# A chunked delta-rule layer with attention on 8 cores: the 32x32 inverse by 16x16 diagonal blocks on VectorE, joined by TensorE products, and part of the filters moved into the scan

## Chip, cores and metric

One Trainium2 chip, 8 cores, each on one batch element of 512 tokens with 128 channels; nothing is exchanged between cores. The metric is the device time in microseconds of the slowest core. All times below are in microseconds unless ns is written.

## The reference, cut to what matters

Per core (one batch element) the layer is an adaptively normalised gated delta-rule attention and then a small attention that takes the place of a feed-forward part. What the change touches is the first:

```
h = layernorm(x) * (1 + scale) + shift
q, k, v = silu(causal 4-tap convolution of h @ W.T), 4 heads of 32
beta = sigmoid(h @ Wb.T)
q, k = l2norm(q), l2norm(k);  v = v * beta;  kb = k * beta
per chunk of 32 tokens and head:
  A = strictly lower part of -(kb @ k.T);  T = inverse of (I - A)
  u = T @ v;  w = T @ kb
scan over the 16 chunks:
  u_i = u - w @ S;  out = q @ S + causal(q @ k.T) @ u_i;  S = S + k.T @ u_i
short filter: 3 taps on v;  long filter: 63 taps on v
gate = MLP(h, statistics of the four paths) -> softmax with a floor
mixed = gated sum of short, long, delta, v -> rms norm -> Wo
```

## The kernel before, in words

Each engine has one written-out queue of instructions, in order, joined by semaphores. Tokens lie in 4 tiles of 128 (t), each with 4 chunks of 32 (TC = 4, NC = 16 chunks, NP = 8 chunk pairs). Channels or (head, position in chunk) lie on the 128 partitions, so that a 32x32 matrix per chunk and head is 32 partitions by 32 columns, and four heads are done side by side by 32x32 products of TensorE.

Before the scan: LayerNorm statistics, modulation, transposes, then k. The first half of k (256 tokens) is one product, and its taps are summed on VectorE (L1234); the second half has its taps folded into four weight matrices wtap (L1229, L537). Products k k^T per chunk (L546), beta by a 512-column product with weights repeated over 32 columns (L550) and a transpose (L1254), squares of k on ScalarE and their sums on VectorE (L1243). They give dk and A (L1268). The inverse X of I - A is then built on VectorE for all chunks and heads at once, the chunk on the partitions: a transpose (L1271), a first level (L290 to L293) for blocks of 2, `level` for blocks of 4 (L303 to L312), `triangular_level` for 8 (L327 to L342) and the last join of the two 16-blocks (L1284 to L1305); two transposes bring it back as TI (L1308, L1309). `inverse_ready` follows.

Meanwhile TensorE's queue does the tapped products of v and q (L527), windows of v for the long filter (L564), the long filter in four quarters (L577: 256 small products, two instructions each counted apart), the modulation rows (L619), the short filter (L584), sums (L593), k q^T (L605), and the hidden layer of the gate for the parts known so far (L598, L613). ScalarE copies what they leave in PSUM. GpSimd makes the weights with taps, the right sides RR (L1166, L1169) and one subtraction (L1172).

Then `make_wu(p)` gives W and U of a pair of chunks (L644), ScalarE copies them (L1009), and the scan takes 16 steps: `scan_w` (L662, L665), VectorE's u (L1321), `scan_u` (L671, L676), VectorE's S (L1329). Products that serve only to keep TensorE occupied (`keep`, L504, counts in KEPT) stand between. Everything that belongs to a tile (gate, mixing, output projection, second norm, q/k/v of the second attention) is a stage that every engine runs at half step 2*TC*(t+1) + LAGS[name][t] (`at_half`, L357). After the stages the second attention is computed.

Of the kernel before, what the change touches and what calls it, by code (L numbers as in the profile page):

```python
# [9 lines left out]
ALU = mybir.AluOpType  # L10
ACT = mybir.ActivationFunctionType
AX = mybir.AxisListType.X
# [7 lines left out]
C = 32  # L20
# [37 lines left out]
    gate_exp=(3, 7, 6, 9),  # L58
    gate_shares=(6, 6, 5, 9),
    mix_terms=(7, 7, 6, 10),  # L60
    square_mixed=(5, 8, 12, 11),
    mix_squares=(8, 8, 8, 11),
    mixed_rms=(9, 9, 12, 15),
    mix_norm=(9, 9, 10, 11),
# [3 lines left out]
    second_rstd=(13, 11, 14, 16),  # L68
    second_norm_end=(13, 12, 14, 15),
    third_stats=(13, 12, 16, 15),  # L70
    third_rstd=(15, 14, 17, 19),
    third_norm=(14, 13, 17, 16),
    turn=(15, 14, 17, 17),
    scale_normed=(15, 16, 18, 22),
    project=(16, 15, 18, 18),
    project_v=(18, 19, 21, 21),
    split0=(16, 18, 22, 29),
    take_v=(21, 24, 24, 31),
    rest1=(16, 17, 19, 20),
    split1=(19, 20, 23, 30),  # L80
    rest2=(20, 20, 21, 21),
    stack_low=(None, 20, 22, 22),
    stack_q=(None, 20, 23, 27),
    stack_high=(None, 22, 22, 40),
    take_q=(None, 21, 24, 24),
    take_low=(None, 24, 30, 41),
    take_high=(None, 24, 27, 60))
# [7 lines left out]
WARM = (11, 1, 2)  # L95

WIN_BANKS = (1, 2, 5, 6)
# [5 lines left out]
KEPT = {0: (5, 0, 0), 1: (2, 0, 1), 2: (1, 5, 2), 3: (2, 2, 0), 4: (0, 1, 2), 6: (0, 1, 1), 7: (1, 3, 3), 8: (0, 1, 6), 9: (3, 0, 0),  # L103
        10: (1, 0, 2), 11: (0, 11, 1), 12: (0, 2, 0), 13: (1, 2, 0), 14: (4, 4, 3), 15: (1, 0, 4), 16: (0, 4, 0), 17: (0, 2, 1),
        18: (2, 0, 2), 19: (0, 2, 5), 20: (0, 0, 1), 21: (2, 3, 5), 23: (5, 0, 3), 24: (4, 0, 2), 25: (1, 1, 0), 26: (0, 1, 0)}

FILLED = {name: n + 1 for n, name in enumerate(("onesb", "constants", "v", "mean_sq", "st", "vaug", "mm"))}
WU_FIRST = 3
TC = NC // NT

# [11 lines left out]
SECOND, N_SECOND = columns([("wq", D), ("wv", D), ("wbeta", D), ("before", C), ("causal", C), ("half", 2), ("fir_short", SHORT), ("mean_of", C)])  # L122
# [20 lines left out]
def build(nc, a, out):  # L143
    with ExitStack() as ctx:
# [70 lines left out]
        kC, qC, bC = sb("kC", T), sb("qC", T), sb("bC", T)  # L215
# [6 lines left out]
        sqk = sqq = sb("sqk", T)  # L222
# [3 lines left out]
        prod, Wt, RS = sb("prod", 2048), sb("Wt", 256), sb("RS", HALF // 2 * C)  # L226
        TI = sb("TI", 2 * T)
# [21 lines left out]
        h2a, h2, base, outb, xnT = bC, sb("h2", T), sb("base", T), xh, sb("xnT", T)  # L249
# [3 lines left out]
        taps_row = qk_rest[:, 0:TAPS * D]  # L253
# [28 lines left out]
        def first_level(dve, steps):  # L282

            n, pair = C // 4, 4 * (C + 1)
# [10 lines left out]
        def level(dve, steps, b, between=lambda: None):  # L295
            n, pair = C // (2 * b), 2 * b * (C + 1)
# [17 lines left out]
        def triangular_level(dve, steps, b):  # L314

            n, m, pair = C // (2 * b), b // 2, 2 * b * (C + 1)
            w4 = Wt[:, 0:n * b * b].rearrange("p (a i k) -> p a i k", a=n, i=b)

            def products(at, i, j, k):
                return prod[:, at:at + n * i * j * k].rearrange("p (a i j k) -> p a i j k", a=n, i=i, j=j)  # L320

            short5, long5 = products(0, m, b, m), products(n * m * b * m, m, b, b)
            for x, i_0, k in ((short5, 0, m), (long5, m, b)):
                for q in range(n):
                    right = xview(q * pair + b * (C + 1) + i_0, [[1, m], [0, b], [C, k]])
                    low = xview(q * pair + b, [[0, m], [C, b], [1, k]])
                    i = dve.tensor_tensor(x[:, q], right, low, ALU.mult)  # L327
                done = steps.did(i)
# [109 lines left out]
        with nc.Block() as block:  # L438
# [34 lines left out]
            def _(pe):  # L473
# [83 lines left out]
                for g, b in enumerate(WIN_BANKS):  # L557
                    if b == 5:
                        pe.wait_ge(s("beta_taken"), 1)
# [1115 lines left out]
```

## Time and profile before

| | us |
|---|---|
| two timed runs | 118.75, 124.87 (median 121.81) |
| the profiled execution | 116.51 |
| its span on the slowest core | 114.7 |
| spans of the 8 cores | 113.5 to 114.7 |

The profile is one execution; its span goes from the first to the last instruction of the slowest core. Engines: PE is TensorE, PEld its weight load, DVE VectorE, ACT ScalarE, POOL GpSimd, SP the DMA queue's engine. Busy time of one engine beside another's does not add up to the span; what counts is which one a stage ends on. An fp32 product is two MATMUL instructions in the counts.

### The profile page before, as it was taken

How to read it: one execution, taken by the hardware profiler on the slowest of the kernel's cores; microseconds unless marked ns; L12 is line 12 of the kernel's file. 1: busy time of each engine (PE TensorE's matmuls, PEld its weight loads, DVE VectorE, ACT ScalarE, POOL GpSimd, SP SyncE). 2: the span in 40 equal slices, each digit the busy share in tenths (PEclk: the TensorE clock that was granted, in tenths of full speed). 3: DMA queues.
4: the chain of work that ended last, by engine and by line, in shares of the span. 5: the costliest groups of instructions: out<-in, count | busy, mean ns of one | idle time of the engine just before them, and what ended most of it. 6: DMA issues, size and time to landing. Idle time of an engine off the chain costs nothing.

```text
span 114.7 us, 4459 instructions; the slowest of 8 cores (113.5 to 114.7 us)
## 1 busy us (share of the span) xinstructions
PE 103.5 (90%) x1867; PEld 64.4 (56%) x1868; DVE 88.6 (77%) x346; ACT 58.4 (51%) x140; POOL 20.0 (17%) x38
## 2 busy tenths in 40 slices
PE   5988997999999999998979999996989996899991
PEld 2445645554544665754745764695658573626770
DVE  1477799999999476679989889978799989831751
ACT  3182405468360132851962694598514442599940
POOL 8015712000313992000000000000004800000000
PEclk9999999999999999999999999999999999999999
DMA  2999999960000200000000113230000000000011
GB/s 37 226 157 206 257 209 388 322 253 5 6 6 6 91 6 6 6 3 6 3 6 0 25 27 91 64 79 3 0 0 0 6 0 0 0 0 6 0 49 49
DMA packets 5493, 7.46 MB, mean 65 GB/s; under 512 B 3473, under 2 KB 4449, under 8 KB 5218
## 3 DMA queue, kind: packets, MB, share of 16 engines
q1 hardware_dynamic: 5328, 7.04, 24.0%
q8 instruction: 15, 0.25, 0.9%
q10 hardware_dynamic: 146, 0.13, 0.4%
q14 instruction: 4, 0.03, 0.1%
HBM read 6.52 MB, written 0.66 MB: 63 GB/s over the span
## 4 chain that ended last, share of the span: by engine, by line
PE 43%; DVE 34%; ACT 9%; issue 6%; DMA 3%; POOL 2%; DVEq 0%; ACTq 0%; POOLq 0%
PE psum L504 11%; DVE mx_tile L1463 4%; DMA c_and_x<-in_c_and_x 3%; PE psum L852 3%; PE psum L671 2%; PE psum L878 2%; PE psum L748 2%; PE psum L886 2%; PE psum L613 2%; DVE early L1271 2%; PE psum L644 2%; PE psum L662 2%; PE psum L799 2%; DVE prod L327 1%; DVE kF L1234 1%
## 5 line engine op out<-in xcount | busy, mean ns | idle before, releaser
L504 PE MATMUL psum<-onesb 128*128 128x384 bf16 x124 | 26.0, 328 | 0.9 <-ACT early L1077 0.9
L504 PEld LDWEIGHTS psum<-onesb 128*128 128x128 bf16 x124 | 10.6, 97 | 6.3 <-issue 1.0
L1463 DVE TENSOR_REDUCE mx_tile<-psum 128x2 f32<-128x512 f32 (+4 forms) x16 | 10.0, 648 | 0.3 <-PE psum L799 0.3
L1191 POOL TENSOR_TENSOR base<-h,fourth 128x512 f32<-128x512 f32 x1 | 1.3, 1267 | 44.1 <-DVE h L1430 44.1
L371 ACT ACT_TABLE_LOAD x6 | 7.7, 1283 | 2.0 <-DVE qk_rest L1200 1.9
L1121 ACT ACTIVATE shared<-psum 128x512 f32<-128x512 f32 (+1 forms) x16 | 8.0, 568 | 1.1 <-remote 0.8
L527 PE MATMUL psum<-hT,early 128*128 128x512 f32 (+3 forms) x16 | 7.3, 598 | 0.0
L1009 ACT ACTIVATE WU<-psum 128x128 f32<-128x128 f32 x8 | 2.2, 275 | 9.9 <-PE psum L644 9.9
L748 PE MATMUL psum<-parts,picks 128*96 128x128 bf16 x93 | 6.2, 219 | 0.1
L748 PEld LDWEIGHTS psum<-parts,picks 128*96 128x96 bf16 x93 | 5.8, 123 | 0.5 <-issue 0.3
L799 PE MATMUL psum<-early 96*128 96x128 bf16 (+3 forms) x41 | 5.6, 245 | 0.4 <-DVE mx_tile L1463 0.2
L483 PE MATMUL psum<-onesb 128*128 128x384 bf16 x14 | 4.5, 482 | 1.2 <-POOL onesb L1137 1.2
L671 PE MATMUL psum<-uC,kC 32*32 32x32 f32 x120 | 4.0, 202 | 1.6 <-DVE uC L1321 1.5
L368 ACT ACT_TABLE_LOAD x4 | 5.1, 1283 | 0.1
L671 PEld LDWEIGHTS psum<-uC,kC 32*32 32x32 f32 x120 | 2.3, 102 | 4.4 <-DVE uC L1321 3.1
L527 PEld LDWEIGHTS psum<-hT,early 128*128 128x128 f32 x16 | 2.9, 190 | 2.9 <-issue 2.9
L662 PEld LDWEIGHTS psum<-S,WU 32*32 32x32 f32 x120 | 2.3, 102 | 3.9 <-DVE S L1329 1.6
L577 PEld LDWEIGHTS psum<-shared 96*32 96x32 f32 x256 | 2.8, 118 | 3.0 <-issue 3.0
L1050 ACT ACTIVATE xnT<-psum,fourth 128x128 f32<-128x128 f32 x4 | 1.8, 458 | 5.1 <-PE psum L718 5.1
L852 PE MATMUL psum<-early 128*128 128x128 bf16 (+3 forms) x31 | 4.3, 264 | 0.1
L662 PE MATMUL psum<-S,WU 32*32 32x32 f32 x120 | 4.0, 201 | 0.2 <-DVE S L1326 0.2
L1329 DVE TENSOR_TENSOR S<-S,psum 128x32 f32<-128x32 f32 x14 | 2.5, 181 | 2.0 <-PE psum L671 1.9
(273 smaller groups left out, 255.3 us busy)
## 6 DMA issues: line engine op xcount, KB each, us to landing
shared<-in_toep SPq DMA_DIRECT2D x1, 1536.0 KB, 15.2
fourth<-in_fourth SPq DMA_DIRECT2D x1, 1098.0 KB, 20.1
third<-in_third SPq DMA_DIRECT2D x1, 838.0 KB, 17.4
picks<-in_picks SPq DMA_DIRECT2D x1, 576.0 KB, 18.2
early<-in_taps SPq DMA_DIRECT2D x2, 256.0 KB, 8.0
early<-qk_slots SPq DMA_DIRECT2D x2, 192.0 KB, 3.8
picks<-in_picks SPq DMA_DIRECT2D x1, 288.0 KB, 17.4
first<-in_first SPq DMA_DIRECT2D x1, 258.0 KB, 4.3
```

The lines of the kernel that those rows point to most:

```text
L368: act.preload_act_table_set("gelu_and_others")
L371: act.preload_act_table_set("natural_log_exp_and_others")
L483: pe.matmul(bank[4][:, P:], onesb[:, 0:P], onesb[:], start=True, stop=True)
L504: pe.matmul(bank[to][:, P:], onesb[:, 0:P], onesb[:], start=False, stop=True, skip_group_check=True)
L527: m = pe.matmul(to[:, d:], wtap4[:, k, TAPS - 1 - d, :], hT[:, 0:T - d], start=d == 0, stop=d == TAPS - 1)
L662: m = pe.matmul(wS(c)[heads[h]], wu[heads[h], c, 0, :], chunk(S, c - 1)[heads[h]], start=True, stop=True)
L671: m = pe.matmul(ku(c)[heads[h]], chunk(kC, c)[heads[h]], chunk(uC, c)[heads[h]], start=True, stop=True)
L748: m = pe.matmul(to[:, h % LOWER], pick(z, r, h), parts5[:, t, r, z], start=r == 0, stop=r == 2)
L799: ins = pe.matmul(bank[MAX_BANKS[i]][:, keys * m:keys * m + keys], qst[0:ROWS, h, P * tq:P * tq + P], kst[0:ROWS, h, first_key:first_key + ...
L852: m = pe.matmul(bank[b][:, c0:c0 + P * QT[h]], kst[:, h, P * kt:P * kt + P], qst[:, h, 0:P * QT[h]], start=True, stop=True)
L1121: act.activation(pT3[:, kt, c_0:c_1], bank[b][:, 0:c_1 - c_0], ACT.Exp).then_inc(s("exp_ready"), 1)
L1463: dve.tensor_reduce(mx3[:, t - 1, ns[0]:ns[-1] + 1], bank[MAX_BANKS[i]][:, 0:keys * len(ns)].rearrange("p (m k) -> p m k", k=keys), AX, AL ...
```

## The change

- k: both halves are one product each with the plain weight (the second one three columns wider), scaled on ScalarE, and both have their three other taps summed on VectorE. The spreading of k's taps, its DMA and the folded weights of k go.
- beta: for each chunk and head a product with one column, straight into the layout wanted; norms: squares of k on ScalarE in the layout of k, summed by products with a column of ones. The transpose and the two reduces on VectorE go. br moves to GpSimd.
- inverse: VectorE inverts only the two 16x16 diagonal blocks of each chunk, side by side on partitions (levels 2, 4, 8 with half as many blocks), and gives TI = diag(X1, X2). The lower left block of the join is left to TensorE: `make_yg(p)` makes Y = TI' R for both right sides and G = I + (low TI), and `make_wu` multiplies G with Y. `low` is a masked copy of A by ScalarE.
- order: q's taps go before the windows; the long filter, modulation rows and two thirds of the short filter go behind the first two `make_yg`, the rest of the short filter, the hidden products, the flat sums and the flat hidden products into scan steps 0 to 4 (LATE, LATE_ACT). ScalarE takes YG behind the windows, modulation rows and long filter.
- keeping products: none in steps 0 to 6, other counts after (103 where there were 99), up to 10 more between the last scores; 16 at the start for 11. Many LAGS change by 1 to 4.

```diff
-    long_stats=(-1, -5, -6, -6),
+    long_stats=(-8, -6, -6, -6),
-    delta_stats=(1, 1, 0, 2),
-    hidden=(2, 2, 1, 4),
-    gelu=(1, 5, 3, 5),
+    delta_stats=(0, 1, 0, 3),
+    hidden=(1, 2, 2, 4),
+    gelu=(1, 2, 4, 6),
...
-WARM = (11, 1, 2)
-WIN_BANKS = (1, 2, 5, 6)
+WARM = (16, 2, 1, 1, 0)
+WIN_BANKS = (1, 2, 3, 0)
...
+KEPT_LAST = (0, 2, 3, 3, 2)
+LATE = {-3: ("windows0", "windows1", "windows2", "windows3",), -1: ("long0", "long1", "long2", "long3", "mod", "short0", "short1",),
+        0: ("short2",), 1: ("hidden0",), 5: ("hidden1",), 7: ("sums",), 13: ("flat",)}
+LATE_ACT = {-2: ("windows0", "windows1", "windows2", "windows3", "vsq", "mod", "long",), 0: ("short",), 3: ("consts",), 4: ("sums",)}
...
         def level(dve, steps, b, between=lambda: None):
-            n, pair = C // (2 * b), 2 * b * (C + 1)
+            n, pair = HALF // (2 * b), 2 * b * (C + 1)
...
-                pe.wait_ge(s("wtap1_ready"), 1)
-                for d in range(TAPS):
-                    m = pe.matmul(bank[3][:, 0:HT], wtap4[:, 1, BACK - d, :], hT[:, HT - d:T - d], start=d == 0, stop=d == BACK)
-                m.then_inc(s("k_made"), 1)
+                pe.matmul(bank[3][:, 0:HT + BACK], w_of[1], hT[:, HT - BACK:], start=True, stop=True).then_inc(s("k_made"), 1)
+                pe.wait_ge(s("second_loaded"), 16)
+                for c in range(NC):
+                    for h in range(H):
+                        m = pe.matmul(bank[5][heads[h], c:c + 1], chunk(hT, c), second[:, w + h:w + h + 1], start=True, stop=True)
...
+                for n in range(2):
+                    pe.wait_ge(s("k_squared"), n + 1)
+                    for c in range(NC // 2 * n, NC // 2 * (n + 1)):
+                        for h in range(H):
+                            m = pe.matmul(bank[0][heads[h], HALF + c:HALF + c + 1], chunk(ksq, c)[heads[h]], ones[heads[h], 0:1], start=True, stop=True)
+                    m.then_inc(s("k_summed"), 1)
...
+                def make_yg(p):
+                    if p >= 2:
+                        pe.wait_ge(s("U_ready"), p - 1)
+                    for c in (2 * p, 2 * p + 1):
+                        for h in range(H):
+                            pe.matmul(yg_bank(p)[heads[h], 2 * C * (c % 2):2 * C * (c % 2) + 2 * C], chunk(TI, c)[heads[h]], rr[heads[h], c], start=True, stop=True)
+                    for h in range(H):
+                        pe.matmul(yg_bank(p)[heads[h], 4 * C:], second[heads[h], eyes:eyes + C], second[heads[h], eyes:eyes + 2 * C], start=True, stop=True)
+                    for c in (2 * p, 2 * p + 1):
+                        for h in range(H):
+                            m = pe.matmul(yg_bank(p)[heads[h], 4 * C + C * (c % 2):4 * C + C * (c % 2) + C], chunk(low, c)[heads[h]], chunk(TI, c)[heads[h]],
+                                          start=False, stop=True, skip_group_check=True)
+                    m.then_inc(s("yg_made"), 1)
...
-                            scaled, inverse = rr[heads[h], c, of_u, :], chunk(TI, c)[heads[h]]
-                            m = pe.matmul(wu_bank(p)[heads[h], i, of_u, :], *((inverse, scaled) if of_u else (scaled, inverse)), start=True, stop=True)
+                            y = yg[heads[h], p, 2 * C * i + C * of_u:2 * C * i + C * of_u + C]
+                            g = yg[heads[h], p, 4 * C + C * i:4 * C + C * i + C]
+                            m = pe.matmul(wu_bank(p)[heads[h], i, of_u, :], *((g, y) if of_u else (y, g)), start=True, stop=True)
...
+                make_yg(0)
+                make_yg(1)
+                run_late(-1)
                 make_wu(0)
...
+                run_late(-2)
+                take_yg(0)
+                take_yg(1)
                 take_wu(0)
...
-                triangular_level(dve, steps, 8)
...
+                level(dve, steps, 4)
+                level(dve, steps, 8, chunk_v)
+                for k in range(2):
+                    i = dve.tensor_scalar(view(prod, HALF * k, [[C, HALF], [1, HALF]]), xview(0, [[1, HALF], [C, HALF]]), half[:, k:k + 1], None, ALU.mult)
+                steps.link(i)
+                dve.transpose(view(TI, 0, [[1, HALF], [HALF, 2], [C, NC]]), view(prod, 0, [[C, HALF], [1, C]])).then_inc(s("inverse_ready"), 1)
```

## Rows read from the trace of the kernel before

**Rows 1.** The page, part 1: busy us, share of the span and instructions of each engine.
```profile
PE 103.5 (90%) x1867; PEld 64.4 (56%) x1868; DVE 88.6 (77%) x346; ACT 58.4 (51%) x140; POOL 20.0 (17%) x38
```

**Rows 2.** Stages: us, busy of each engine, granted clock, DMA share, GB/s.
```profile
31.00:37.20 6.20, 5.96 (x206) 3.00 (x206) 6.13 (x8) 1.78 (x3) 1.62 (x3) 1.00 0.02 5
...
46.00:76.00 30.00, 27.78 (x544) 18.45 (x535) 25.79 (x157) 19.01 (x44) 0.00 (x0) 1.00 0.13 29
```

**Rows 3.** The chain that ended last, ahead of the scan: start, us, what.
```profile
30.17 1.05 POOL RR L1169
31.22 2.73 issue
33.99 1.28 POOL hm L1172
35.31 1.98 PE psum L613 x4
...
37.95 0.92 PE psum L504 x5
```

**Rows 4.** VectorE in order of time: start, us, line, operation, forms, idle before.
```profile
9.63 1.51 DVE L1234 SCALAR_TENSOR_TENSOR kF<-psum,first,kF 128x255 f32<-128x255 f32 x3 [0.36 <-ACT kF L963]
...
15.93 0.69 DVE L1268 TENSOR_TENSOR A<-kk,dk 128x512 f32<-128x512 f32 x1
16.66 1.94 DVE L1271 STREAM_TRANSPOSE early<-A 128x1024 f32<-128x1024 f32 x1
...
18.81 0.19 DVE L290 TENSOR_TENSOR Wt<-early 128x16 f32<-128x16 f32 x1
...
19.68 0.80 DVE L303 TENSOR_TENSOR prod<-early 128x64 f32<-128x64 f32 x4
...
20.86 0.70 DVE L1276 STREAM_TRANSPOSE paths<-vP 128x512 f32<-128x512 f32 x1
...
22.11 0.42 DVE L312 TENSOR_REDUCE early<-prod 128x64 f32<-128x256 f32 x1
...
27.35 0.33 DVE L1284 TENSOR_SCALAR RS<-early,second 128x128 f32<-128x128 f32 x1
...
34.72 0.68 DVE L1305 TENSOR_REDUCE RS<-prod 128x64 f32<-128x512 f32 x1
...
36.40 0.59 DVE L1309 STREAM_TRANSPOSE TI<-RS 128x256 f32<-128x256 f32 x1
...
38.07 0.18 DVE L1318 COPY uC<-WU 128x32 f32<-128x32 f32 x1 [0.56 <-ACT WU L1009]
```

**Rows 5.** The tile early: duration in ns min/median/max, starts, forms.
```profile
L327 DVE TENSOR_TENSOR prod<-early x4: 366/482/590, 22.6 to 23.7; 128x128 f32<-128x128 f32 x2, 128x256 f32<-128x256 f32 x2
```

**Rows 6.** TensorE in order of time, same columns.
```profile
11.65 0.75 PE L546 MATMUL psum<-kF 32*32 32x32 f32 x64 [0.27 <-ACT kF L965]
...
14.07 3.69 PE L527 MATMUL psum<-hT,early 128*128 128x512 f32 x8
...
23.77 0.83 PE L577 MATMUL psum<-shared 96*32 96x16 f32 x64
...
37.23 0.26 PE L644 MATMUL psum<-TI,RR 32*32 32x32 f32 x8
...
38.80 0.26 PE L671 MATMUL psum<-uC,kC 32*32 32x32 f32 x8
...
49.53 0.26 PE L671 MATMUL psum<-uC,kC 32*32 32x32 f32 x8
```

**Rows 7.** ScalarE in order of time, same columns.
```profile
19.20 2.05 ACT L978 ACTIVATE shared<-psum 96x512 f32<-96x512 f32 x4 [0.81 <-PE psum L564]
23.88 0.65 ACT L980 ACTIVATE qF<-psum 128x512 f32<-128x512 f32 x1 [2.62 <-PE psum L527]
24.55 1.28 ACT L371 ACT_TABLE_LOAD   x1
...
37.76 0.28 ACT L1009 ACTIVATE WU<-psum 128x128 f32<-128x128 f32 x1 [3.85 <-PE psum L644]
```

More of the change, by code:

```diff
@@ L623, in _ @@
-                long_filter(1)
-                short_filter((1, 2))
-                long_filter(2)
+                late = {}
+                for n in range(4):
+                    late[f"windows{n}"] = partial(windows, n)
+                    late[f"long{n}"] = partial(long_filter, n)
+                for d in range(SHORT):
+                    late[f"short{d}"] = partial(short_filter, (d,))
+                for k in range(2):
+                    late[f"hidden{k}"] = partial(hidden_h, k)
@@ L626, in _, with run_late @@
+                late.update(mod=modulation_rows, sums=flat_sums, flat=hidden_flat)
+                def run_late(at):
+                    for name in LATE.get(at, ()):
+                        late[name]()
+                run_late(-3)
                 pe.wait_ge(s("q_ready"), 1)
-                hidden_h(0)
-                long_filter(3)
-                flat_sums()
                 kq(0)
-                hidden_h(1)
                 kq(1)
-                hidden_flat()
+                run_late(-2)
@@ L831, in _ @@
                     keep(step, 2)
+                    run_late(3 * step + 2)
                 def turn_maxima(g):
@@ L916, in _ @@
                     scores(i)
+                    for _ in range(KEPT_LAST[i - EARLY]):
+                        pe.matmul(bank[1][:, P:], onesb[:, 0:P], onesb[:], start=False, stop=True, skip_group_check=True)
                 turn_maxima(0)
@@ new lines, in _ @@
+                for n in range(2):
+                    act.wait_ge(s("k_summed_taps"), n + 1)
+                    act.activation(kF[:, HT * n:HT * n + HT], kF[:, HT * n:HT * n + HT], ACT.Silu).then_inc(s("k_ready"), 1)
+                    act.wait_ge(s("k_ready"), n + 1)
+                    act.activation(ksq[:, HT * n:HT * n + HT], kF[:, HT * n:HT * n + HT], ACT.Square).then_inc(s("k_squared"), 1)
+                act.wait_ge(s("beta_made"), 1)
+                act.activation(beta[:], bank[5][:, 0:NC], ACT.Tanh, scale=0.5).then_inc(s("beta_tanh"), 1)
@@ new lines, in take_sums @@
+                def take_sums():
+                    act.wait_ge(s("flat_sums_made"), 1)
+                    act.activation(stF, bank[0], ACT.Copy)
+                    act.wait_ge(s("filled"), FILLED["mean_sq"])
+                    act.activation(mean_sq[2 * C:4 * C], bank[0][0:2 * C], ACT.Square).then_inc(s("flat_sums_taken"), 1)
+                late = {f"windows{g}": partial(take_windows, g) for g in range(NT)}
+                late.update(vsq=square_v, mod=take_mod_rows, consts=gate_constants, short=take_short, long=take_long, sums=take_sums)
@@ L1269, in _ @@
                 dve.wait_ge(s("A_ready"), 1)
[L1270 to L1272 removed]
+                steps.link(dve.transpose(view(early, 2 * TAPS * 3 * D, [[C, HALF], [1, C]]), view(A, 0, [[1, HALF], [HALF, 2], [C, NC]])))
+                left, right = (xview(HALF * k, [[C, HALF], [1, HALF]]) for k in range(2))
+                steps.link(dve.scalar_tensor_tensor(left, right, half[:, 1:2], left, ALU.mult, ALU.add))
+                steps.link(dve.memset(X[:, 0:HALF * C:C + 1], 1.0))
                 first_level(dve, steps)
```

320 lines of the change are left out of this document (136 added, 184 removed).

## The prediction, made before the change was run

> **What bounds the kernel now.** The page's busy times come first: TensorE 90%, VectorE 77% of the span [rows 1]. TensorE's share includes products made only to keep it running, so it is no bound by itself, and I read the stages instead. In the 6.2 us before the scan, VectorE and TensorE are both full at the granted clock of 1.00 (2.4 GHz); in the 30 us from 46 us on VectorE has 25.8 us of work [rows 2]. The chain of waits then shows what ends last before the scan: not the inverse alone. It leaves VectorE at RR on GpSimd, goes through issue time on TensorE, the subtraction hm on GpSimd and the two flat hidden products of L613 (four instructions), and only then reaches the first W/U products [rows 3]. VectorE's order of instructions gives the other branch: A is there at 16.62, the inverse (L1271 to L1309) ends at 36.99 [rows 4]. So two branches arrive within 0.4 us: 20.4 us of VectorE, and the filters, modulation and gate products on TensorE. Taking away one of them moves the start of the scan only down to what the other leaves.
>
> **Up to A.** The taps memset, DMA, one spreading product and the VectorE multiply of wtap go. The second half of k now needs what the first needs: a scaled copy and three tap sums on VectorE, 1.51 us for three [rows 4]. They run from about 11.15 to 12.65, so the second Silu ends near 13.1, 1.2 us later than now; its kk products (64 instructions, 0.75 us, [rows 6]) end near 14.0. The 512-column beta product and a VectorE transpose go, also two reduces. In their place come 64 one-column products for beta and 64 for the norms, two instructions each. The trace has none of one column and this pattern; the nearest rows have 16 columns (the long filter, 64 instructions in 0.83 us, 0.75 without the tail of the last: 11.7 ns each) and 32 columns (kk, about the same pace) [rows 6]. Each set is then 128 x 11.7 ns = 1.5 us; bounds 0.8 us (if a column were nearly free) and 3 us (double). Beta has cover: it follows the second k product, from about 9.3 to 10.8, and kk waits for Silu until 11.65 [rows 6]; by the slow bound 0.8 us of it would show. The norms are on the path: 14.0 to 15.4, then three short VectorE steps (0.65 us) and A, 0.69. A is there at 16.85, against 16.62: a loss of 0.2 us, bounds -0.5 and +1.7.
> The row above says 11.7 ns per instruction at full clock. The Trainium skill (TensorEngine Tiling (Array Packing), "Instruction Overhead") says that a matmul of one column takes as long as one of 60; worked out at 2.4 GHz that is an estimate of 25 ns and 3.2 us per set, with A 1.8 us later. The rule speaks against this part; it is rival (c) below.
>
> **The inverse on VectorE.** From 16.9: a transpose of 512 strided elements instead of 1024 (1.94 us for these; half, rounded up since the first-level pieces were strided too: 1.05); joining the halves, like one tap sum, 0.5; memset 0.1; first level four steps of 0.22, as now; level 4 with two blocks for four: products 0.4 + 0.3, two reduces of 0.3 and their links, 1.4 [rows 4]. Level 8 with one block: products of 512 elements, the first strided. The rows give 0.37 for 128 and 0.59 for 256 such elements [rows 5], so 1.0; the second 0.7; two reduces at 0.68; V's transpose, moved here, 0.63 net; with links 3.8. Then two masked copies of 256 (128 take 0.33, so 0.47 each) and a transpose of 512 with strides on both sides, a little over the first, 1.1. Sum 9.9: inverse ready at 26.8 instead of 36.99. Everything from level 16 on (the row sums and 1024-element products) is gone; it was the bulk of the saving of 10.2 us.
>
> **What is late next.** TensorE, and ScalarE with it. V and q taps follow the norms: 15.4, 2 x 3.4 us, q made at 22.5 (eight instructions of 512 columns 3.69 with the tail, 3.4 without, so 0.85 a product of two [rows 6]). ScalarE: q Silu 0.65 to 23.2, table load 1.28, four window copies 2.05 [rows 7], the last at 26.5. GpSimd's RR for v, after V's transpose at 23.3, ends before 25: hidden. The extra table loads and the Ln/Exp of the norms lie between tanh (13.7) and v made (19.0), hidden; uncovered they'd cost 2.6 us. TensorE does windows and kq until about 25.6, waits for the inverse, and then, because of the order of the queue, does before the W/U products: two YG sets (each 2 x 4 products of 64 columns, four of 64, 2 x 4 of 32; at the pace of L577 and 64 columns taking 107 ns a set of four, 0.45 us each), the long filter, 4 x 0.75 = 3.0, the modulation product, 0.85. That is 31.65. The first short filter waits for ScalarE's copies of the modulation rows: until 32.8. Two short filters 1.7: 34.5. From the first W/U product to the first copy into uC now takes 37.23 to 38.07, 0.84 us (ScalarE's WU copy between, [rows 4, 6, 7]). First uC at 35.35: gain 2.7 us out of the 10.2 won on VectorE.
>
> **What is given back in the scan.** Moved here: one short filter, two hidden_h products, each 0.85; the flat sums 1.0 (four such products side by side, estimated a little over one); the two flat hidden products 1.7; six YG sets 2.7: 8.0 us on TensorE in steps 0 to 5. Taken away: the 25 keeping products of steps 0 to 6, at 0.92 us for five [rows 3] 4.5 us. By steps (time of scan_u's first product; now 38.80 for step 0 and 49.53 for step 6 [rows 6]): step 0 at 35.85, behind short2; hidden0 and YG put step 1 at 37.9, hidden1 puts step 2 at 39.9, the flat sums put step 3 at 41.95. The flat sums are made at 41.6, ScalarE copies and squares (1.2), GpSimd subtracts (1.28 [rows 3]): 44.15. TensorE's queue meets `hidden_flat` behind step 4, near 43.8, and waits; two products 1.7, the hidden product for tile 0 0.45: 46.35. So step 5 is at 46.85. Behind ScalarE's gelu (0.65) and table load (1.28 [rows 7]), which can start only then, stands the copy of YG 7; make_wu(7) waits for it in front of scan_u(6): 49.15, a gain of 0.4 us, and step 7 starts some 0.5 us earlier. The bounds: 2.5 us if the three waits overlap better than that, -1.5 us if each queue is behind by one table load.
>
> **After step 6** the work is the same and VectorE-bound, 25.8 of 30 us [rows 2]; it passes the gain on. Half the LAGS change by 1 to 4; they only exchange places in four queues. The trace has no row for an exchange: VectorE's idle time in the 30 us, 4.2 us, bounds a gain, 3 us is kept for it, and two missed places of a table load, 2.6 us, the loss. I take 0, since only order moves. Keeping products after step 6 rise from 99 to 113, 2.3 us of TensorE, ten of them beside the last maxima on VectorE; nothing to 1 us. Long_stats(0) moves on VectorE from step 3 to step 0, where it stands before scan_state(0) while TensorE is busy with short2: nothing.
>
> **Sum.** The profiled execution took 116.51 us with a span of 114.7, so 1.8 us lie around it. Minus 0.5: 116.0, factor 0.996. The runs shown are 118.75 and 124.87, median 121.81; the profiled one is nearer the lower, so I put the factor on 118.75: 118.2. About 2% is what a measurement of this kernel can tell from no change.
>
> **Rivals.** (a) The scan start's gain survives. If ScalarE and GpSimd are ready before TensorE meets hidden_flat, or the changed places of tiles 1 to 3 win back VectorE idle time, 2.7 us to 5 us remain: 112 to 113.8 profiled, or 114 to 116 by the runs. For it: the keeping products leave the first steps, and VectorE loses some 10 us of work altogether. Against it: TensorE's list above. Chance 0.32.
> (b) TensorE's clock falls. Now it is 1.00 in every stage [rows 2], with gaps of under 1 us. In the change it waits near 25.6 to 26.8 and again near 31.7 to 32.8, without keeping products, and what follows is wholly on the chain. At 1.2 GHz the stretch 26.8 to 34.5, some 6.6 us of products, would cost up to as much again, 3 to 6 us: 119 to 122 profiled, 121 to 124 by the runs. It decides from the point where half of that stretch runs at the lower level (3.3 us). Chance 0.15.
> (c) One-column products are not cheap: by the slow bound a set takes 3 us, A comes 1.7 us later, and the chain from the inverse on with it: 117.7, or 119.7 to 120. Chance 0.08; the 16- and 32-column rows have one pace, which speaks for an issue-bound price. By its rule the Trainium skill's page TensorEngine Tiling (Array Packing) would give this case.
> (d) The diagonal blocks do what they say but ScalarE, with YG copies of 0.35 us and the gelu tables, holds more steps than 6: steps 4 to 7 later by 1 to 3 us, 117 to 119.
>
> **How the numbers follow.** My case 0.38, (a) 0.32, (b) 0.15, (c) 0.08, (d) 0.07. A little of my case, with its gain bound of 2.5 us, also passes the 2%: faster by over 2% 0.36. Slower by over 2% are (b), most of (d), some of (c): 0.21. Within 2%: 0.43. The likeliest case alone is 116 to 120. The range, 113.5 to 121.5, reaches into (a) and (b) and leaves out their ends.
>
> **What would show it.** A at 16.9; the inverse's last transpose ending near 26.8; L1271's successor near 1.05 us; the one-column products at 11 to 12 ns each; TensorE without work for about 1 us before short0; first uC at 35.4; a wait of TensorE on hm near 44; scan_u(6) at 49.2; the granted clock at 1.00 between 25 and 35 us. I am wrong if the clock falls there, if step 6 keeps more than 2 us, or if the stretch from step 7 to the end differs from 65 us by more than 1.5 us.

## The result and the profile after

The changed kernel takes 143.2 to 146.7 us in 11 runs, median 144.88, against 121.69 (116.85 to 126.64, 10 runs) for the kernel before: a ratio of 1.227, 95% interval 1.218 to 1.237. It is 23% slower where 0.4% faster was forecast. The profiled execution took 143.91 us with a span of 142.1, so 27.4 us more span than before. (The kernel before, and several kernels below, also have disturbed executions some 6% longer; the ratios use undisturbed ones on both sides.)

From the page of the changed kernel, TensorE's busy share, the granted clock and the DMA share in 40 slices of 3.55 us.

```profile
PE   6992070999745579987798997999978899999993
...
PEclk9997555589995555999969999999999999999999
DMA  4899999100200000000000000013400000000001
```

TensorE is nearly without work in slices 4, 5 and 7, and its clock is at half (5 in tenths: 1.2 GHz) in slices 5 to 8 and again in 13 to 16, about 43 to 57 us. Before it was 1.00 in both stages of [rows 2], and on the mean of the whole span. The chain of waits has these pieces of issue time ahead of the scan (start, us, what):

```profile
11.89 6.75 issue
...
21.18 3.65 issue
...
38.10 2.18 issue
...
41.92 1.81 issue
...
45.64 2.09 issue
```

"Issue" is time in which an engine waits for nothing that the profile shows. Before, the chain had one such piece of 2.73 us ahead of the scan, beside work of other engines [rows 3]; now five pieces of 1.8 to 6.75 us, 16.5 us together, lie on it. VectorE, which needs the products, is busy for only 0.56 of the first 6.7 us (stages below). TensorE in order of time shows where exactly they begin and end:

```profile
8.98 1.25 PE L515 MATMUL psum<-second,hT 128*32 128x1 f32 x128
...
11.18 0.72 PE L524 MATMUL psum<-kF 32*32 32x32 f32 x61 [0.68 <-ACT kF L980]
18.64 0.31 PE L524 MATMUL psum<-kF 32*32 32x32 f32 x3 [6.75 <-issue]
18.89 0.50 PE L461 MATMUL psum<-onesb 128*128 128x384 bf16 x1
19.31 1.08 PE L524 MATMUL psum<-kF 32*32 32x32 f32 x64
20.19 0.99 PE L531 MATMUL psum<-ones,ksq 32*32 32x1 f32 x60
24.84 1.12 PE L531 MATMUL psum<-ones,ksq 32*32 32x1 f32 x68 [3.65 <-issue]
25.89 8.84 PE L501 MATMUL psum<-hT,early 128*128 128x512 f32 x16
...
40.99 0.93 PE L558 MATMUL psum<-shared 96*32 96x16 f32 x74
43.73 1.91 PE L558 MATMUL psum<-shared 96*32 96x16 f32 x128 [1.81 <-issue]
47.73 0.94 PE L558 MATMUL psum<-shared 96*32 96x16 f32 x54 [2.09 <-issue]
...
51.73 3.75 PE L568 MATMUL psum<-vP,fir_diag 128*128 128x512 f32 x4 [1.05 <-ACT modR L1011]
```

Count the products between the holes, each MATMUL record with its weight load as two instructions. From 18.64: 3 + 1 + 64 + 60 = 128 MATMULs, 256 instructions, then the hole of 3.65 us. Between the two holes of the long filter (from 43.73) again 128 MATMULs. Counted from the start, the trace has 443 instructions of TensorE before the first hole (220 MATMULs, 220 weight loads and 3 waits for semaphores), then 699, 1211, 1467 and 1723: always 443 plus a multiple of 256. These five numbers are the same on all eight cores. The hole doesn't fall on an operation or a wait; it falls inside a row of equal products, on a number. TensorE has run out of instructions.

The trace also shows instructions arrive, in packets of 16 KB on a queue of their own. The packets that start at 16.14, 22.29, 37.45, 41.40 and 45.38 us take 0.9 to 1.35 us each, and one of the five holes ends 1.2 to 1.5 us after each has landed. The queue's line for 37.0 to 46.4 us (packets, MB, share):

```profile
q8 instruction: 3, 0.05, 2.2%
```

The stages, as in [rows 2] (columns: us, busy time of TensorE, its weight loads, VectorE, ScalarE, GpSimd; granted clock, DMA share, GB/s):

```profile
11.90:18.60 6.70, 0.00 (x0) 0.00 (x0) 0.56 (x2) 2.19 (x4) 1.87 (x5) 0.53 0.96 239
18.60:26.00 7.40, 3.71 (x197) 3.22 (x197) 1.28 (x4) 0.00 (x0) 0.00 (x0) 0.50 0.92 339
...
76.50:142.00 65.50, 59.36 (x823) 39.44 (x809) 50.72 (x220) 36.64 (x93) 3.79 (x3) 1.00 0.07 18
```

From 11.9 to 18.6 us TensorE has no instruction at all, and the DMA share is 0.96. In the last row 65.5 us of span hold the 823 MATMULs after scan step 6; before, the stretch from step 6 (49.53, [rows 6]) to the end was 65.2 us. All but some 0.4 us of the loss of 27.4 us lies ahead of that. VectorE, the rows that answer to [rows 4]:

```profile
26.71 0.69 DVE L1307 TENSOR_TENSOR A<-kk,dk 128x512 f32<-128x512 f32 x1
27.44 1.06 DVE L1309 STREAM_TRANSPOSE early<-A 128x512 f32<-128x512 f32 x1
...
31.57 1.06 DVE L310 TENSOR_TENSOR prod<-early 128x512 f32<-128x512 f32 x1
...
36.15 1.06 DVE L1324 STREAM_TRANSPOSE TI<-prod 128x512 f32<-128x512 f32 x1
...
56.44 0.18 DVE L1333 COPY uC<-WU 128x32 f32<-128x32 f32 x1 [18.01 <-ACT WU L1048]
```

The inverse itself does what was said: from A ready (27.40) to the last transpose's end (37.21) 9.8 us, for 9.9 forecast and 20.4 before. But A comes 10.6 us later than forecast, and the first copy into uC stands at 56.44, for 38.07 before.

### The profile page after: what moved, and what is told of

The parts are those of the page before. It is cut to its first block, busy times and chain, and to the rows that moved or that the text cites. A ratio compares the mean times of both kernels' runs of the same rounds, so it can differ in the third digit from the quotient of the medians.

```text
span 142.1 us, 5574 instructions; the slowest of 8 cores (139.5 to 142.1 us)
## 1 busy us (share of the span) xinstructions
PE 113.8 (80%) x2429; PEld 73.3 (52%) x2429; DVE 77.5 (55%) x323; ACT 64.2 (45%) x152; POOL 20.9 (15%) x40
## 4 chain that ended last, share of the span: by engine, by line
PE 61%; DVE 16%; issue 16%; ACT 3%; DMA 2%; DVEq 0%; ACTq 0%
PE psum L501 6%; PE psum L482 6%; PE psum L568 4%; PE psum L754 3%; PE psum L558 3%; DMA c_and_x<-in_c_and_x 2%; PE psum L604 2%; DVE mx_tile L1478 2%; PE psum L865 2%; PE psum L668 2%; PE psum L891 2%; PE psum L677 2%; PE psum L693 2%; PE psum L805 2%; PE psum L899 2%
## 5 line engine op out<-in xcount | busy, mean ns | idle before, releaser
L482 PE MATMUL psum<-onesb 128*128 128x384 bf16 x103 | 20.9, 327 | 0.8 <-ACT early L1116 0.8
L482 PEld LDWEIGHTS psum<-onesb 128*128 128x128 bf16 x103 | 9.1, 97 | 5.4 <-issue 0.9
L1336 DVE TENSOR_TENSOR uC<-WU,psum 128x32 f32<-128x32 f32 x15 | 2.7, 178 | 11.7 <-PE psum L668 11.7
L501 PE MATMUL psum<-hT,early 128*128 128x512 f32 (+3 forms) x16 | 8.8, 714 | 0.0
L524 PE MATMUL psum<-kF 32*32 32x32 f32 x128 | 2.1, 217 | 7.4 <-issue 6.7
L461 PE MATMUL psum<-onesb 128*128 128x384 bf16 x20 | 6.2, 470 | 1.2 <-POOL onesb L1183 1.2
L558 PE MATMUL psum<-shared 96*32 96x16 f32 x256 | 3.8, 213 | 3.9 <-issue 3.9
L524 PEld LDWEIGHTS psum<-kF 32*32 32x32 f32 x128 | 1.7, 128 | 8.1 <-issue 7.2
L1221 POOL TENSOR_TENSOR hm<-hm 128x512 f32<-128x512 f32 x1 | 1.3, 1262 | 31.6 <-ACT hm L1033 31.6
L568 PE MATMUL psum<-vP,fir_diag 128*128 128x512 f32 x6 | 5.1, 974 | 1.1 <-ACT modR L1011 1.1
L501 PEld LDWEIGHTS psum<-hT,early 128*128 128x128 f32 x16 | 3.6, 233 | 4.4 <-issue 4.4
## 6 DMA issues: line engine op xcount, KB each, us to landing
shared<-in_toep SPq DMA_DIRECT2D x1, 1536.0 KB, 16.5
picks<-in_picks SPq DMA_DIRECT2D x1, 288.0 KB, 17.5
```

What stands on the lines that cost most here:

```text
L461: pe.matmul(bank[4][:, P:], onesb[:, 0:P], onesb[:], start=True, stop=True)
L482: pe.matmul(bank[to][:, P:], onesb[:, 0:P], onesb[:], start=False, stop=True, skip_group_check=True)
L501: m = pe.matmul(to[:, d:], wtap4[:, k, TAPS - 1 - d, :], hT[:, 0:T - d], start=d == 0, stop=d == TAPS - 1)
L524: m = pe.matmul(half_bank(6, n)[heads[h], C * c:C * c + C], k_chunk[heads[h]], k_chunk[heads[h]], start=True, stop=True)
L558: m = pe.matmul(bank[1][heads[h], NC * j:NC * j + NC], toep[0:WIN, C * ch:C * ch + C], win[0:WIN, ch:ch + D * (NC - 1) + 1:D], start=True, ...
L568: m = pe.matmul(bank[0], fir_diag[:, D * d:D * d + D], vP[:, PAD - d:PAD - d + T], start=d == 0, stop=d == SHORT - 1)
```

## The experiments

Each experiment has its expectation, as written down before the run. Two theories ran against each other: that TensorE lacks instructions, which come in blocks and late while the loads run (supply), and that the small products or the clock carry a price of their own. Times are those of the profiled executions, the kernel before beside them.

**1. The small products alone, in the kernel before.** The same products with other columns of the weights, and the wide beta product then overwrites what they wrote.

```diff
+                pe.wait_ge(s("second_loaded"), 16)
+                w = SECOND["wbeta"].start
+                for c in range(NC):
+                    for h in range(H):
+                        pe.matmul(bank[5][heads[h], c:c + 1], chunk(hT, c), second[:, w + DH * h:w + DH * h + 1], start=True, stop=True)
```

> The kernel before with 64 one-column products of beta added ahead of kk (256 instructions with their weight loads); their results are overwritten by the 512-column beta product, so nothing of the computation changes. Theory 1 (supply of instructions): TensorE has 443 instructions at hand at the start and gets more in blocks of 256, late while the transfers of the load phase run. Without the addition it reaches number 443 near 23 us, with it near 12.4 us, in kk of the first half; so a gap of 4 to 7 us with no releaser stands there, the clock falls to about 0.5 in it, and the span grows by 8 to 15 us. Theory 2 (price of a small product): 128 instructions of 11.7 ns, mostly under the wait for k: plus 0 to 1 us, at most 2.

127.42 us; before 116.80 beside it, so plus 10.6. TensorE:

```profile
10.45 1.25 PE L544 MATMUL psum<-second,hT 128*32 128x1 f32 x128
11.62 0.69 PE L551 MATMUL psum<-kF 32*32 32x32 f32 x57
19.62 0.33 PE L551 MATMUL psum<-kF 32*32 32x32 f32 x7 [7.31 <-issue]
...
22.89 5.03 PE L527 MATMUL psum<-hT,early 128*128 128x512 f32 x8
```

The 128 MATMULs take 1.25 us, less than the 1.5 forecast. Then kk stops 7 of its 64 MATMULs short, after instruction 443 again, for 7.31 us (4 to 7 expected), and the tap products of v take 5.03 us for 3.69 [rows 6] since the clock fell to 0.5 in the hole. Supply predicts the place and about the size; a price of the products predicts neither.

**2. The same time of TensorE in few instructions.** Eight keeping products (16 instructions) at that place.

```diff
+                warm(8)
```

> Control for the added one-column products: the kernel before with eight keeping products of 384 columns (16 instructions, 1.3 us of TensorE, as long as the 256 small instructions took) at the same place. Theory 1 (supply): 16 more instructions move number 443 by almost nothing: no gap in kk, span plus 0 to 1 us. Theory 2 (TensorE's time at that place is what counts): a gain or loss like that of the small products, plus 8 us or more.

118.09 against 117.19, plus 0.9, no hole before 17 us, clock 1.00 there. What counts is the number of instructions, not the time they take.

**3. The same 256 instructions after the loads**, near 26 us.

```diff
                 short_filter((0,))
+                w = SECOND["wbeta"].start
+                for c in range(NC):
+                    for h in range(H):
+                        pe.matmul(bank[5][heads[h], c:c + 1], chunk(hT, c), second[:, w + DH * h:w + DH * h + 1], start=True, stop=True)
                 long_filter(1)
```

> The kernel before with the same 64 one-column products (256 instructions, results overwritten), but near 26 us, behind the first short filter tap, when the loads are done, instead of ahead of kk. Theory 1 (supply, worse under the loads): blocks now come every 3.5 to 4 us, so 256 more instructions cost TensorE up to one block, 1 to 3 us of gap or none, in a branch that ends together with VectorE's inverse: plus 1 to 4 us for the 8 to 11 of the early place. Theory 2 (a fixed price of the products): the same 8 to 11 us here.

120.66 us against 116.8 to 118.4 for the kernel before on the same chip: plus 2.3 to 3.8, about a third of the early place. The two stages ahead of the scan:

```profile
24.00:31.00 7.00, 6.47 (x252) 3.71 (x245) 6.86 (x15) 4.35 (x13) 1.05 (x1) 1.00 0.16 61
31.00:37.20 6.20, 5.91 (x249) 3.33 (x237) 5.57 (x8) 2.34 (x5) 1.74 (x2) 1.00 0.03 5
```

TensorE holds its clock on this core and shows three shorter holes, 0.47 us after instruction 699, 0.29 after 1211 and 0.92 after 1467; the first copy into uC is at 40.81 for 38.07. So the same instructions cost 10.6 us while the loads run and about 3 us after (single executions).

**4. The changed kernel with its one-column products undone**: beta by the 512-column product and a transpose, squares and sums as before; 508 instructions fewer.

```diff
-                for c in range(NC):
-                    for h in range(H):
-                        m = pe.matmul(bank[5][heads[h], c:c + 1], chunk(hT, c), second[:, w + h:w + h + 1], start=True, stop=True)
-                m.then_inc(s("beta_made"), 1)
+                pe.matmul(bank[5], second[:, SECOND["wbeta"]], hT[:], start=True, stop=True).then_inc(s("beta_made"), 1)
...
-                            m = pe.matmul(bank[0][heads[h], HALF + c:HALF + c + 1], chunk(ksq, c)[heads[h]], ones[heads[h], 0:1], start=True, stop=True)
```

> The changed kernel with beta and the norms made as before (512-column product, transpose and two reduces on VectorE): 508 fewer instructions of TensorE ahead of the inverse, everything else as changed. Theory 1: number 443 is reached only in kq, when the loads are done; the gaps of 6.75 and 3.65 us go, and with them the half clock of v's and q's tap products: A near 16 us for 26.7, profiled time 144 down to 128 to 132. The gaps inside the long filter stay. Theory 2: the one-column products cost 2 x 1.2 us less 1.5 us of VectorE work: 142 to 144.

129.82 us, minus 14.1 on the changed kernel: half of the loss from this part alone. A is ready at 15.66 for 27.40, the inverse at 25.45, 11.5 us before the kernel before has it. But the scan still starts at 42.55, 4.5 us later than before. TensorE:

```profile
12.69 7.11 PE L501 MATMUL psum<-hT,early 128*128 128x512 f32 x16
...
21.48 1.29 PE L586 MATMUL psum<-qF,kF 32*32 32x32 f32 x128
25.51 0.65 PE L621 MATMUL psum<-RR,TI 32*32 32x64 f32 x16 [2.74 <-DVE TI L1321]
...
30.34 1.91 PE L548 MATMUL psum<-shared 96*32 96x16 f32 x128 [1.07 <-issue]
34.06 0.95 PE L548 MATMUL psum<-shared 96*32 96x16 f32 x56 [1.82 <-issue]
```

The tap products run at full clock. Then come kq (128 MATMULs in 1.3 us) and a wait for the inverse until 25.5; then the YG sets and the four quarters of the long filter in a row are stopped at 26.37, 29.26 and 32.25 for 0.51, 1.07 and 1.82 us, with the clock at half until 42 (3.7 us for two short filter taps that took 2.0). So long rows of small products run dry after the loads too. The clock needs no hole to fall: on this core it is at half from 24.5 us, inside the wait for the inverse. On five of the eight cores TensorE waits 2.6 to 2.7 us there and the clock falls in that wait or at its end; on the other three it waits 0.9 us and the clock falls near 30 us, behind holes.

**5. The order alone**: the filter quarters between 512-column products, same instructions.

```diff
-        -1: ("long0", "long1", "long2", "long3", "mod", "short0", "short1",)
+        -1: ("long0", "mod", "long1", "short0", "long2", "short1", "long3",)
```

> The changed kernel with the queue order long0, mod, long1, short0, long2, short1, long3 in place of long0 to long3, mod, short0, short1; same instructions. Theory 1: the 512-column products between the quarters give the next block time to arrive; the gaps of 1.8 and 2.1 us in the long filter shrink or go, minus 2 to 5 us with the clock. Theory 2: no change beyond 1 us.

140.27, minus 3.6. The holes at 1467 and 1723 are gone; the one at 1211, ahead of the filter, stays at 2.45 us. The kernel before had the quarters spread like this (L571 to L628).

**6 and 7. Is it the loads that delay the blocks?** First the last 2.1 MB held back until A is ready, then all 5.4 MB until the first half of k is ready (11.1 us).

```diff
+                sp.wait_ge(s("A_ready"), 1)
                 sp.dma_start(fourth[:], a["fourth"])
```

> The changed kernel with the loads of fourth, narrow and the two picks (2.1 MB of the 5.5 MB) issued only once A is ready. Theory 1a (blocks wait behind other transfers): the gap of 6.75 us shrinks to 3 to 5 us and the one of 3.65 to 1 to 3 us, total 135 to 140. Theory 1b (a block takes its 4 us anyhow): the gaps stay, total within 1 us of 144.

```diff
+                sp.wait_ge(s("k_ready"), 1)
                 sp.dma_start(toep[0:WIN, :], a["toep"])
```

> The changed kernel with all large loads (the long filter's matrix, third, fourth, narrow, picks: 5.4 MB) issued only when the first half of k is ready at 11.1 us. Theory 1a (the block of instructions waits behind the transfers of the load phase): the block asked for near 9.6 us is there by 13 to 14 us, the gap of 6.75 us shrinks to 1 to 3 us. Theory 1b (a block takes 9 us in this phase for another reason): the gap stays over 6 us. The next block meets the full load and stays late in both.

The first gives 141.65 (135 to 140 expected): holes of 6.18 (expected 3 to 5, missed) and 0.91 us for 6.75 and 3.65. On the eight cores they are 5.4 to 6.2 and 0.9 to 1.5, for 5.9 to 7.3 and 3.4 to 3.9 in the changed kernel: the second shrank, the first hardly. The second gives 143.29, but look at the holes:

```profile
10.88 0.77 PE L525 MATMUL psum<-kF 32*32 32x32 f32 x61 [0.68 <-ACT kF L981]
12.84 0.32 PE L525 MATMUL psum<-kF 32*32 32x32 f32 x3 [1.19 <-issue]
...
22.05 1.12 PE L532 MATMUL psum<-ones,ksq 32*32 32x1 f32 x68 [6.66 <-issue]
```

The first has shrunk from 6.75 to 1.19 us, and the second has grown from 3.65 to 6.66, as it now meets the full load (on the eight cores 0.9 to 1.2 and 6.4 to 7.8 us). The queues show the block itself as one packet of 16 KB on a queue of its own. In the changed kernel there is none among the 143 packets from 9.5 to 16 us; it comes at 16.1:

```profile
DMA packets 143, 1.55 MB, mean 239 GB/s; under 512 B 16, under 2 KB 16, under 8 KB 53
...
q1 hardware_dynamic: 143, 1.55, 104.8%
```

```profile
q8 instruction: 1, 0.02, 26.3%
```

With the loads held back it is there at 10.2:

```profile
q8 instruction: 1, 0.02, 12.2%
```

So a block that comes under the loads comes late. In the kernel before the first one is late too, its packet starts at 17.61 us, but there instruction 443 is only reached at 24. Moving the loads moves the hole with it; with a second burst of small products close behind, there was no gain in total.

**8 and 9. The scan.** The changed kernel has no keeping products in steps 0 to 6, and 20 products more per step. In the kernel before, first without the one, then also with products of YG's form into columns that nobody reads.

```diff
-KEPT = {0: (5, 0, 0), 1: (2, 0, 1), 2: (1, 5, 2), 3: (2, 2, 0), 4: (0, 1, 2), 6: (0, 1, 1), 7: (1, 3, 3), 8: (0, 1, 6), 9: (3, 0, 0),
+KEPT = {7: (1, 3, 3), 8: (0, 1, 6), 9: (3, 0, 0),
...
```

> The kernel before without the 25 keeping products of scan steps 0 to 6, as the change has it. All theories: within 1.5 us of 116.8, faster if the keeping products stood in the way, slower if the clock falls (then the granted clock in the scan is under 1.00). It is the base for the next one.

```diff
+                    if step < NP - 2:
+                        extra(step)
```

`extra` issues for one pair 4 + 4 products of 64 columns (TI by rr), 4 more of 64, and 4 + 4 of 32 (kC by TI), all 32x32, as make_yg does.

> The kernel before without the keeping products of steps 0 to 6 and with 20 products of YG's form (80 instructions, 0.45 us of TensorE) behind each of steps 0 to 5, into columns that nobody reads; the computation is as before. Theory 1 (supply): a step then takes 208 instructions, and at 256 per 3.5 to 4 us it lasts 2.8 to 3.2 us for some 1.5: steps 1 to 6 grow by 5 to 9 us in all, with gaps that no releaser explains. Theory 2 (TensorE's busy time): 6 x 0.45 = 2.7 us at most, less what hides in waits.

120.01 and 123.67, for 117.19 before: plus 2.8, then 3.7 more. The stage from 43 to 49 us without, and then with the extra products, and the chain of the latter:

```profile
43.00:49.00 6.00, 4.46 (x153) 3.58 (x153) 3.31 (x26) 3.12 (x8) 0.55 (x1) 0.50 0.01 3
```

```profile
43.00:49.00 6.00, 3.77 (x216) 3.24 (x206) 3.66 (x27) 1.70 (x6) 0.60 (x1) 0.62 0.02 5
```

```profile
40.65 1.78 issue
...
44.11 1.78 issue
```

The first number was missed (at most 1.5 us expected), but its cause was named, the clock. Without the keeping products the first three steps last 1.3 us each, for 1.4 to 2.5 before, and in spite of a hole of 1.05 us after instruction 1723 this kernel reaches scan_u of step 6 at 48.37, 1.2 us ahead. But its clock is at 0.50 from 42.0 to 59.0 us, from ahead of that hole on, and behind step 6 it needs 69.7 us for 65.2. This is the slowest core; the other seven have spans of 115.0 to 115.8, for 113.4 to 115.4 on the cores of the kernel before.

With the extra products, the holes after 1723 and 1979 are 1.78 us each, and one of 0.74 follows after 2235. From step 0 to step 6 the scan takes 17.2 us for 10.2 without them: 7.0 more, 4.3 of them these holes (on the eight cores 16.8 to 17.4, for 9.4 to 12.1). Theory 1 said 5 to 9 for these steps and theory 2 at most 2.7, so the steps speak for supply. The total grows by only 3.7, as less of the time behind step 6 is spent at half clock (6.0 us for 10.6).

**10. The three cuts together**, with the identity of G added by one 128-row product for four 32-row ones.

```diff
-                    for h in range(H):
-                        pe.matmul(yg_bank(p)[heads[h], 4 * C:], second[heads[h], eyes:eyes + C], second[heads[h], eyes:eyes + 2 * C], start=True, stop=True)
+                    pe.matmul(yg_bank(p)[:, 4 * C:], ident, second[:, eyes:eyes + 2 * C], start=True, stop=True)
```

> The changed kernel with the three cuts together: beta and norms as before, the filter quarters between 512-column products, and the identity of G added by one 128-row product for four 32-row ones (96 instructions fewer in the scan, same sums). Theory 1 (supply): minus the 14 us of the first, minus 3 of the second, minus 1 to 2 of the third: 124 to 127, still above 117, since six steps of the scan keep 196 instructions each, over the 256 per 3.5 to 4 us that arrive. Theory 2 (the gains do not add, as the clock is what they share): 128 or more.

126.64, 128.26, 128.26 and 128.18 us in four runs, the first one profiled: three of four at theory 2's number (128 or more), and all far from what was needed. The cuts don't add, and the clock is one reason. No hole of over 1.2 us is left ahead of the scan, but on six of the eight cores TensorE waits 2.6 to 2.9 us for the inverse, and the clock falls in this wait or within 2.3 us behind it. Cores 0 and 3 wait 0.9 and 1.0 us and keep it. The stretch from 26 to 38 us on core 3, then on core 4, the slowest:

```profile
26.00:38.00 12.00, 10.36 (x388) 6.34 (x388) 1.31 (x10) 2.76 (x8) 0.00 (x0) 1.00 0.11 28
```

```profile
26.00:38.00 12.00, 11.60 (x258) 6.46 (x250) 0.03 (x1) 0.87 (x2) 0.00 (x0) 0.50 0.09 27
```

The scan starts at 36.85 and 37.18 on the two cores that keep the clock and at 37.95 to 41.08 on the six others; in the kernel before it starts at 37.1 to 38.1.

The run also shows the scan when blocks come in time. The first four steps still last 2.6 to 2.9 us (on core 4 scan_u at 41.93, 44.73, 47.59, 50.33) at full clock, for 1.4 to 2.5 before. On core 3 steps 0 to 6 take 17.5 us for 10.7, more than the 6.1 us that its span of 120.8 is over the 114.7 before. One step's YG and what follows:

```profile
44.94 0.41 PE L621 MATMUL psum<-RR,TI 32*32 32x64 f32 x16
45.27 0.43 PE L623 MATMUL psum<-second,first 128*128 128x64 f32 x2
45.64 0.33 PE L626 MATMUL psum<-TI,low 32*32 32x32 f32 x16
45.89 1.12 PE L579 MATMUL psum<-hT,third 128*128 128x512 f32 x2
```

Y 0.33, the identity 0.37, low 0.25 us until the next may start: 0.95 us for a YG that was put at 0.45. In the changed kernel, where all of it is 32x32, it is 0.57 (57.76 to 58.33). The single wide product between 32x32 ones costs more than the 12 instructions it saves.

**11 and 12. The new k path alone, in the kernel before**: both halves with the taps on VectorE, no folded weights, beta ahead of kk, no one-column products. Then the same with more keeping products ahead of the two halves of kk. First the product in place of wtap's, then the change from the one kernel to the other:

```diff
-                for d in range(TAPS):
-                    m = pe.matmul(bank[3][:, 0:HT], wtap4[:, 1, BACK - d, :], hT[:, HT - d:T - d], start=d == 0, stop=d == BACK)
-                m.then_inc(s("k_made"), 1)
+                pe.matmul(bank[3][:, 0:HT + BACK], w_of[1], hT[:, HT - BACK:], start=True, stop=True).then_inc(s("k_made"), 1)
```

```diff
                 pe.matmul(bank[5], second[:, SECOND["wbeta"]], hT[:], start=True, stop=True).then_inc(s("beta_made"), 1)
-                warm(1)
+                warm(6)
...
-                        warm(1)
+                        warm(3)
```

> The kernel before with the change's first part alone, and without its one-column products: both halves of k with the taps on VectorE, no folded weights for k, beta's 512-column product ahead of kk. A is ready 1 us earlier (14.97 to 15.93 between the two kernels that show it) and TensorE has 10 instructions less. If VectorE's inverse is what the scan waits for: minus 0.5 to 1.0 us (0.992 to 0.996). If the filters' branch on TensorE or its supply of instructions binds: no change within 0.3%.

> The kernel before with the change's k part as in the run on that part, and keeping products where TensorE stood for 1.1 us ahead of kk: six for one behind beta, three for one behind the first kk. If that gap is why the clock fell to half in v's tap products (5.4 us for 3.7) and so why the part was 1.5% slower: the clock stays at 1.00, the filters' branch starts 0.6 us earlier than before, and the kernel is 0.3 to 1 us faster than before (0.992 to 0.998). If the clock falls from something else: again 1.01 to 1.02.

The first: ratio 1.015 (1.005 to 1.025), slower. A is ready 0.36 us earlier (16.26; 1 us was expected), the inverse 0.26 earlier, and the scan starts 1.05 us later. TensorE has no work from 10.24 to 11.34; the clock falls, and v's tap products take

```profile
13.46 5.39 PE L523 MATMUL psum<-hT,early 128*128 128x512 f32 x8
```

for 3.69 [rows 6]. The gap is 1.1 us on all eight cores, and the clock falls behind it on four of them: there the scan starts 2.2 to 2.4 us after the inverse is ready, on the other four 0.9 us. With the gap filled the granted clock stays at 1.00 in this stage on all eight, uC is first written at 37.75 (0.3 us earlier), and the ratio is 1.002 (0.998 to 1.006; 0.992 to 0.998 was expected): no difference. That fits two branches that end together ahead of the scan, but VectorE's was only 0.1 us shorter here. The stronger sign is experiment 10: on core 3 the inverse is ready at 26.0 and the scan starts at 37.2 all the same.

## Why the prediction was wrong

**The step that failed** is in "Up to A": "Each set is then 128 x 11.7 ns = 1.5 us". As TensorE's time it was on the high side (beta's 128 MATMULs took 1.25 us). It priced the products by their duration and left out that each is two instructions (a MATMUL and its weight load) which have to arrive. The kernel before has some 70 instructions of TensorE ahead of kk, the changed one some 320; so instruction 443 comes at 11.9 us, under the loads, and not near 24 us as before. No rival had it. The YG sets, put at 0.45 us each in the same way, ran into it again in the scan (experiment 9). The Trainium skill (Runtime: NRT & Kernel Launch, "Instruction fetch mechanics") says that instructions come in blocks of 256 by a DMA queue of the sequencer's own; the holes at 443 + 256 n agree. It also says that crossing a block's boundary is mostly hidden; here it was hidden before and cost up to 7.3 us where a block was used up in under 4 us or asked for under the loads.

**Point by point.**
- A at 16.85: measured 27.40. The excess of 10.6 us is the two holes, 6.75 + 3.65 = 10.4.
- The inverse in 9.9 us: 9.8. The pieces held too: the transpose 1.06 (1.05), level 8's first product 1.06 (1.0), the last transpose 1.06 (1.1), the two masked copies 0.81 (0.94).
- First uC at 35.35: 56.44, so 21.1 us late. Five holes are 16.5 us. The rest is the half clock: 8.84 us for taps put at 6.8 with a tail of 0.3 (1.7), 2.08 for a modulation product of 1.1 (1.0), 3.75 for two short filter taps of 2.0 (1.8). Together 21.0; this is an account of sizes; no run divides holes and clock. (The forecast's own terms give 31.55 where it has 31.65; that is of no weight.)
- A wait of TensorE of about 1 us for the modulation rows: 1.05 us, right.
- scan_u of step 6 at 49.15: 76.55. Another 6.3 us are lost in the scan. Holes of 0.26, 0.68 and 1.20 us are seen, and 3.3 us, at half clock, for the flat products put at 1.7. The wait on hm that was forecast there isn't seen: these products follow the YG set at once (69.87). For the rest the steps were under-sized, 2.4 us from step 0 to 1 for 2.0. How the 6.3 us divide was not measured apart.
- From step 6 to the end: 65.6 us, for 65.2 before. That the work after it passes on whatever comes was right. The LAGS and the other keeping products change nothing together; apart they were not measured.
- Granted clock at 1.00 between 25 and 35 us: 0.85 from 26 to 37.
- Rival (b), the fall of the clock in the wait for the inverse, at 3 to 6 us. In the changed kernel there is no such wait (YG follows the inverse at once), and the clock falls around holes that the rival didn't have. But with the long holes gone its mechanism is there: in experiments 4 and 10 TensorE waits 2.6 to 2.9 us for the inverse on most cores, where about 1 us was forecast, and the clock falls. In experiment 10 that puts the start of the scan 1 to 4 us behind that of the cores that keep the clock. It is a second cause that stood behind the first.
- Rival (c) put a price on the one-column products' duration. 128 of them took 1.25 us, 9.8 ns each with four side by side, against 11.7 forecast; the duration was not it, and the 25 ns estimated in the prediction are not what the trace shows.
- The gain was limited from the start, as forecast, by TensorE's branch: with the inverse ready at 25.7 and 26.0 and the clock held (cores 0 and 3 of experiment 10) the scan began at 36.9 and 37.2, for 37.1 to 38.1 before. The forecast had 35.35.

**What stays open.** The division of the loss inside the scan, and of the whole loss between the holes and the clock. Most experiments are single executions. And whether any spacing of these instructions beats the kernel before: from A to step 6 the changed kernel has some 2,400 TensorE instructions where the one before has 1,800, and the three cuts tried left it some 9% slower (128.2 us for 116.9 to 117.7).

## What to carry to other kernels

Count an engine's instructions as you count its time.
## What the runs showed of the hardware

- The holes of over 1 us of TensorE ahead of and in the scan that are put down to issue fall after 443 + 256 n of its instructions (MATMULs, weight loads and waits) in the kernels here that have them. In the changed kernel each ends 1.2 to 1.5 us after a packet of 16 KB has landed on the instruction queue. In starved stretches blocks become usable 3.5 to 4.0 us apart (40.27, 43.73, 47.73). Under the full loads one took until 18.6 us; with the loads held back until 12.8.
- Without 25 keeping products in steps 0 to 6 the kernel before has its clock at 0.50 from 42.0 to 59.0 us and a hole of 1.05 us after instruction 1723 (with them none there), and is 2.8 us slower (single executions).
- After TensorE idled for 1.1 us (10.24 to 11.34 on the slowest core) the clock fell to 1.2 GHz in the products that followed on four of eight cores; with that stretch filled it did so on none.
- One 128-row product of 64 columns between 32x32 ones holds up the queue by 0.37 us (45.27 to 45.64), the four 32-row ones in its place by 0.12 (57.98 to 58.10 in the changed kernel).
